# GpSimd adds the biases to the sublayers' inputs, ScalarE makes softplus before it copies B and C, and VectorE takes a quarter of the scalings in the state recurrence

### Which function is being tuned?

```python
x = layernorm(x + ((v * streams[0]).transpose(0, 2, 1) @ w_out + b_out))   # sublayer 0
x = layernorm(x + (xhat * gamma + beta))                                  # sublayer 1
x = layernorm(x + (bitlinear(h, w2) + b2))                                # sublayer 2
# sublayer 3, the recurrence: d_inner = 256, 16 states
u, res = silu((x @ W_in)[..., :d_inner]), (x @ W_in)[..., d_inner:]
delta = softplus(u @ W_delta + b_delta)
Bm, Cm, A = u @ W_B, u @ W_C, -exp(A_log)
def step(h, inp):
    d_t, B_t, C_t, u_t = inp
    h = exp(d_t[..., None] * A) * h + d_t[..., None] * B_t[:, None, :] * u_t[..., None]
    return h, einsum('bdn,bn->bd', h, C_t)
x = layernorm(x + ((ys + u * D_param) * silu(res)) @ W_out)
x = layernorm(x + (einsum('bqhe,hed->bqd', attended, Wo) + bo))           # sublayer 4
```

### Which lines change?

1. `added` on TensorE becomes one product with the identity. The sum of input and bias is made by GpSimd beforehand, in SBUF (`biased`, 128 x 512 floats), for four sublayers. In sublayers 1 and 2 TensorE and PSUM drop out of it: VectorE reads GpSimd's sum from SBUF, and in sublayer 2 ScalarE's copy of the sum falls away too.
2. In the recurrence ScalarE makes the two steps of softplus (Exp, Ln) before it copies B and C from PSUM, where they stood behind those copies.
3. The transposed delta*u goes to banks 0 and 1 in place of 2 and 3; ScalarE scales the first state straight from PSUM, and copies it to SBUF after that.
4. `VE_STATES`: the scalings of 4 of the 16 states of a lane are made by VectorE, one instruction of 128 x 1024 in place of four by ScalarE, placed behind the scan two states before.
5. The table `LANE_RUNS` is made anew for all five engines (not shown).

```diff
--- before.py
+++ after.py
@@ -98,6 +98,7 @@
     LANES = 2
     WB = 4
     XT_TURNS = 6
+    VE_STATES = [(2, 6, 10, 14), (4, 8, 12, 15)]
     SUMS_BY = [('PDADPDPD', 'PDADPDAD'), ('PDADPDAD', 'PDADPDPD')]
     SLACK = -2.0 ** -20
     HC_COLS = H * C
@@ -293,12 +294,12 @@
 
         TURNS = dict(
             x_loaded=16, ctx_loaded=16, mask_loaded=16, stored=16, x_ready=6, turned=14, xT_ready=9,
-            u_ready=6, conv0=2, v1_ready=1, y_ready=1, v3_ready=1, o_ready=5, var_ready=14, rstd_ready=14,
+            u_ready=6, conv0=2, v1_ready=1, y_ready=1, v3_ready=1, o_ready=4, var_ready=14, rstd_ready=14, xb_ready=4,
             s_ready=9, l_ready=9, p_ready=9, pT_ready=1, q_ready=5, qT_ready=5, h_ready=4, hpre_ready=4,
             g_ready=8, silu_u=2, silu_r=2, d_ready=2, bc_ready=2, delta_ready=2, bc_sb=2,
-            bc_out=16, C_even=128, C_odd=128, dA_ready=16, dz_ready=16, dbu_done=16, scan_done=16,
-            hc_done=16, y_acc=17, yg_ready=1, k_ready=5, ksq_ready=2, kn_ready=1, kT_ready=1, v_ready=4,
-            v_sb=4, qsq_ready=4, xr_ready=1, sim_ready=4, sim_sb=4, wh_ready=32, wh_used=32, z_ready=8,
+            bc_out=16, C_even=128, C_odd=128, dA_ready=16, dz_ready=12, dzv_ready=4, dbu_done=16, scan_done=16,
+            hc_done=16, y_acc=17, yg_ready=1, k_ready=5, ksq_ready=2, kn_ready=1, kT_ready=1, v_ready=3,
+            v_sb=3, qsq_ready=4, xr_ready=1, sim_ready=4, sim_sb=4, wh_ready=32, wh_used=32, z_ready=8,
             g_sb=8, hw_ready=4, pair_full=18, pair_free=18, aq_ready=4, own_done=26, pn_ready=8, wT_ready=12,
             asum_ready=6, softplus_step=4, kvar_ready=1, krstd_ready=1, m_sb=2, ssq_done=4,
             rd_ready=8, wT_turned=12, at_used=12)
@@ -575,31 +576,35 @@
         MEM = dict(k=14.5, kT=32.0, v=(36.5, 38.5, 42.5), stage=4.5)
 
         LANE_RUNS = dict(
...
         def in_turn(program, lane_runs):
 
@@ -720,12 +725,11 @@
                         mm = pe.transpose(PS[s][:, bank, k * P:(k + 1) * P], of[:, k, :], ident[:])
                     mm.then_inc(G("turned", s), 1)
 
-                def added(to, of, bias):
-
-                    pe.matmul(to, ident[:], of[:].rearrange("p k d -> p (k d)"), start=True, stop=False,
+                def added(s, to, turn_of):
+
+                    w.reach(G("xb_ready", s), turn_of)
+                    pe.matmul(to, ident[:], R[s][:].rearrange("p k d -> p (k d)"), start=True, stop=False,
                               skip_group_check=True)
-                    return pe.matmul(to, ident[:], spread(bias[:], 1, NB), start=False, stop=False,
-                                     skip_group_check=True)
 
                 def hyena(s, b):
                     ps = PS[s]
@@ -757,7 +761,7 @@
                     yield 3.2
                     w.reach(G("conv0", s), 2)
                     pe.wait_ge(p_late, ALL_LATE)
-                    added(ps[:, 1, :], XI[s], b_out)
+                    added(s, ps[:, 1, :], 1)
                     yield 4
                     w.next(G("v3_ready", s))
                     for k in range(NB):
@@ -788,8 +792,6 @@
                         mm = pe.matmul(ps[:, 3, k * P:(k + 1) * P], PT[s][:, k * P:(k + 1) * P], CT[s][:],
                                        start=True, stop=True)
                     mm.then_inc(G("o_ready", s), 1)
-                    yield 3.1
-                    added(ps[:, 2, :], X[s], beta).then_inc(G("o_ready", s), 1)
 
                 def bitffn(s, b):
                     ps = PS[s]
@@ -817,11 +819,8 @@
                             mm = pe.transpose(ps[:, k, :].bitcast(BF16)[:, j * P:(j + 1) * P],
                                               HQ[s][:, k, j * P:(j + 1) * P], ident_bf[:])
                         mm.then_inc(G("turned", s), 1)
-                    yield 4.5
-                    w.next(G("qT_ready", s), 2)
-                    added(ps[:, 1, :], X[s], b2).then_inc(G("v_ready", s), 1)
                     yield 5
-                    w.next(G("qT_ready", s), NB - 2)
+                    w.next(G("qT_ready", s), NB)
                     for k in range(NB):
                         for j in range(FK):
                             mm = pe.matmul(ps[:, 0, k * P:(k + 1) * P], HT[s][:, k, j, :], q2T[:, j, :],
@@ -860,19 +859,20 @@
                     mm.then_inc(G("bc_ready", s), 1)
                     yield 2.8
                     w.next(G("delta_ready", s), 2)
-                    w.next(G("bc_sb", s))
+                    w.next(G("bc_sb", s), 2)
                     for k in range(NB):
                         for j in range(DJ):
                             at = k % 2 * DI + j * P
-                            mm = pe.transpose(ps[:, 2 + k // 2, at:at + P], DU[s][:, j, k * P:(k + 1) * P], ident[:])
+                            mm = pe.transpose(ps[:, k // 2, at:at + P], DU[s][:, j, k * P:(k + 1) * P], ident[:])
                     mm.then_inc(G("turned", s), 1)
                     for n in range(NS + 1):
                         if n < NS:
                             yield (3.7, 4.0)[s] + n
-                            w.next(G("dz_ready", s))
-                            if n == 0:
-                                w.next(G("xT_ready", s))
+                            if n in VE_STATES[s]:
+                                w.next(G("dzv_ready", s))
                             else:
+                                w.next(G("dz_ready", s))
+                            if n >= 1:
                                 w.next(G("scan_done", s))
                             for j in range(DJ):
                                 for k in range(NB):
@@ -881,6 +881,8 @@
                             mm.then_inc(G("dbu_done", s), 1)
                         if n >= 1:
                             yield (4.2, 4.8)[s] + n
+                            if n == 1:
+                                w.next(G("xT_ready", s))
                             w.next(G("hc_done", s))
                             for k in range(NB):
                                 for j in range(DJ):
@@ -1013,7 +1015,7 @@
                     yield 10 + off
                     scores(0)
                     yield 10.5 + off
-                    added(ps[:, 3, :], X[s], a_bo)
+                    added(s, ps[:, 3, :], 4)
                     due = None
                     for u in range(2 * NB):
                         if u + 1 < 2 * NB:
@@ -1192,9 +1194,6 @@
                             yield 4
                         turned(s, HT[s][:, k].rearrange("p a b -> p (a b)"),
                                ps[:, k, :].bitcast(BF16)[:, 0:F], "qT_ready")
-                    yield 4.6
-                    w.reach(G("v_ready", s), len(GROUPS) + 1)
-                    copy(R2[s][:].rearrange("p k d -> p (k d)"), ps[:, 1, :], G("v_sb", s))
 
                 def scan(s, b):
                     ps = PS[s]
@@ -1218,17 +1217,17 @@
                                                    bias=m_bdelta[:, j:j + 1])
                         ins.then_inc(G("softplus_step", s), 1)
                     yield 2
+                    w.next(G("softplus_step", s), DJ)
+                    nc.scalar.activation(SPE[s][:], SPA[s][:], ACT.Exp, scale=-1.0).then_inc(G("softplus_step", s), 1)
+                    yield 2.2
+                    w.next(G("softplus_step", s))
+                    nc.scalar.activation(SPA[s][:], SPE[s][:], ACT.Ln, bias=1.0).then_inc(G("softplus_step", s), 1)
+                    yield 2.6
                     w.next(G("bc_ready", s))
                     copy(BCR[s][:], ps[0:2 * NS, 3, :], G("bc_sb", s))
-                    yield 2
+                    yield 2.7
                     w.next(G("bc_ready", s))
                     copy(BT[s][:].rearrange("p k n -> p (k n)"), ps[:, 0, 0:NB * NS], G("bc_sb", s))
-                    yield 2.2
-                    w.next(G("softplus_step", s), DJ)
-                    nc.scalar.activation(SPE[s][:], SPA[s][:], ACT.Exp, scale=-1.0).then_inc(G("softplus_step", s), 1)
-                    yield 2.4
-                    w.next(G("softplus_step", s))
-                    nc.scalar.activation(SPA[s][:], SPE[s][:], ACT.Ln, bias=1.0).then_inc(G("softplus_step", s), 1)
                     for n in range(NS):
                         yield 3 + n
                         if n == 0:
@@ -1242,12 +1241,21 @@
                         ins.then_inc(G("dA_ready", s), 1)
                         if n == 0:
                             yield 3.4
-                            turned(s, DUT[s][:].rearrange("p (a b) c -> p a (b c)", a=2), ps[:, 2:4, :], "xT_ready")
+                            w.next(G("turned", s))
+                            w.next(G("bc_sb", s), 2)
+                            for k in range(NB):
+                                ins = nc.scalar.activation(DZ[s][:, 0, k, :], ps[:, k // 2, k % 2 * DI:(k % 2 + 1) * DI],
+                                                           ACT.Identity, scale=BT[s][:, k, 0:1])
```

(68 more changed lines are left out.)

### Where does the old version spend its time?

How to read it: one execution, slowest core, us unless ns; L and a number is a source line. 1 busy time by engine, 2 the same in 40 slices (tenths; PEclk the granted TensorE clock), 3 DMA queues, 4 the chain that set the end, 5 groups by cost and what they waited for, 6 DMA issues and landing times.

```text
span 1086.6 us, 13799 instructions
## 1 busy us (share of the span) xinstructions
PE 816.7 (75%) x4536; PEld 591.9 (54%) x4536; DVE 768.4 (71%) x1635; ACT 697.3 (64%) x2068; POOL 298.3 (27%) x175
## 2 busy tenths in 40 slices
PE   1769485677898788988786775766688889988882
PEld 1547244566565546566555454455556664565562
DVE  1167845777755558899989677657865556999994
ACT  1423559997667665896754357678665777796660
POOL 3021102776455401000011213437554541000000
PEclk9888696988989888999999786789988999989997
DMA  8200001221100000000100001122210000000000
GB/s 239 60 1 2 0 25 49 78 78 59 49 1 1 1 0 1 18 1 1 27 1 10 1 22 30 40 60 76 71 39 1 0 1 1 1 1 1 1 1 21
DMA packets 27250, 29.06 MB, mean 27 GB/s; under 512 B 7220, under 2 KB 17194, under 8 KB 27178
## 3 DMA queue, kind: packets, MB, share of 16 engines
q1 hardware_dynamic: 25208, 26.20, 8.3%
q10 hardware_dynamic: 1970, 1.97, 0.6%
HBM read 26.33 MB, written 1.84 MB: 26 GB/s over the span
## 4 chain that ended last, share of the span: by engine, by line
DVE 35%; PE 30%; ACT 17%; issue 6%; POOL 6%; DMA 1%; POOLq 0%; DVEq 0%; ACTq 0%
DVE mem L1786 10%; ACT mem L1310 7%; POOL mem L1846 5%; DVE mem L1610 5%; DVE mem L1769 5%; ACT mem L1354 4%; PE ps L879 2%; PE ps L984 2%; PE ps L932 2%; PE ps L1105 2%; PE ps L1058 2%; DVE x L1414 2%; PE ps L846 2%; PE ps L888 1%; PE ps L1007 1%
## 5 line engine op out<-in xcount | busy, mean ns | idle before, releaser
L1826 POOL TENSOR_TENSOR rs<-ve,minus_half 128x4 f32<-128x4 f32 (+1 forms) x56 | 88.5, 1580 | 536.0 <-DVE ve L1407 422.2
L1610 DVE TENSOR_TENSOR_SCAN mem<-mem,ps 128x1024 f32<-128x1024 f32 x64 | 145.2, 2281 | 65.1 <-PE ps L879 64.8
L1846 POOL TENSOR_TENSOR mem<-mem 128x1024 f32<-128x1024 f32 x64 | 151.7, 2379 | 141.8 <-DVE mem L1610 129.0
L1105 PE MATMUL ps<-ident,mem 128*128 128x128 f32 x1024 | 140.6, 288 | 42.3 <-DVE mem L1786 37.8
L1786 DVE SCALAR_TENSOR_TENSOR mem<-mem 128x1024 f32<-128x1024 f32 x128 | 161.0, 1281 | 14.3 <-ACT mem L1354 11.8
L1354 ACT ACTIVATE mem<-mem 128x32 f32<-128x32 f32 x768 | 167.0, 314 | 3.7 <-PE ps L1105 3.7
L1105 PEld LDWEIGHTS ps<-ident,mem 128*128 128x128 f32 x1024 | 119.1, 148 | 82.5 <-DVE mem L1786 65.1
L1136 ACT ACTIVATE mem<-ps 128x1024 f32<-128x1024 f32 (+6 forms) x128 | 94.1, 748 | 108.2 <-PE ps L1058 52.5
L1310 ACT ACTIVATE mem<-ps,mem,rs 128x77 f32<-128x77 f32 x256 | 102.3, 437 | 45.3 <-DVE mem L1663 45.3
L1240 ACT ACTIVATE mem<-mem,m_A 128x511 f32<-128x511 f32 x128 | 84.1, 711 | 48.6 <-DVE mem L1610 46.6
L879 PE MATMUL ps<-ident,mem 128*128 128x128 f32 x512 | 79.3, 307 | 42.8 <-DVE mem L1610 26.4
(11 more groups left out here) (237 smaller groups left out, 1331.1 us busy)
## 6 DMA issues: line engine op xcount, KB each, us to landing
mem<-bc_rows SPq DMA_DIRECT2D x64, 256.0 KB, 3.3
mem<-in_x_dram SPq DMA_DIRECT2D x4, 256.0 KB, 3.0
mem<-key_rows SPq DMA_DIRECT2D x2, 512.0 KB
out_dram<-x SPq DMA_DIRECT2D x4, 256.0 KB, 2.3
mem<-in_mask_BxSxS_ik_dram SPq DMA_DIRECT2D x4, 154.0 KB, 3.1
mem<-n_L_ffn_expert_down_dram SPq DMA_DIRECT2D x1, 512.0 KB
mem<-in_L_xattn_Wo_dram SPq DMA_DIRECT2D x1, 512.0 KB
mem<-in_L_xattn_Wv_dram ACTq DMA_DIRECT2D x1, 512.0 KB
```

What stands on the lines that cost most here:

```text
L1105: mm = pe.matmul(ps[:, e // 4, (e % 4) * P:(e % 4 + 1) * P], WH[s][:, (k * PH + h) % WB, e * P:(e + 1) * P], ident[:], start=(h == 0 and e ...
L1610: nc.vector.tensor_tensor_scan((HS, TU)[n % 2][s][:].rearrange(flat), dA[s][:, n % 2].rearrange(flat), dbu.rearrange(flat), 0.0, ALU.mult, ...
L1846: nc.gpsimd.tensor_tensor(HC[s][:, n % 2], (HS, TU)[n % 2][s][:], spread(CQ[s][:, n % 2, :], 1, DJ), ALU.mult)\
```

### How long did it take before?

| | |
|---|---|
| time before, median of 3 runs | 1079.09 us (1075.49 to 1084.47) |
| profiled execution, own time | 1088.42 us |
| its span | 1086.6 us |
| mean granted TensorE clock | 0.884 |
| PE busy | 816.7 us (75%) |
| DVE busy | 768.4 us (71%) |
| ACT busy | 697.3 us (64%) |
| POOL busy | 298.3 us (27%) |

### What was expected?

The prediction took ScalarE as the fullest engine of the first pass's recurrence (70.14 of 80 us). It summed gains of 10 + 5 + 3 + 2 - 1 = 19 us to 1060 us, between 1039 and 1081 us.

### What happened to the run time?

The edit saved 3.3% of the run time.

The kernel after takes 1045.04 us (median of 4 runs, 1042.55 to 1047.48), the kernel before 1081.78 us beside it (1075.49 to 1084.53). The ratio is 0.9668, 95% interval 0.9615 to 0.9722: 3.3% faster, about 36 us.

What follows compares the result with a forecast made beforehand.

Steps and rivals of the forecast that it cites:

- moving a quarter of the scalings: Recurrence: ScalarE falls from 2.99 to 2.57 us a state, VectorE rises from 2.27 to 2.57; about 10 us, then 5.
- 2.9 us a state instead of 3.2: First-pass recurrence: both engines balanced but neither kept full, so 32 x 0.3 = about 10 us gained.
- Softplus ahead of the copies, and the first state scaled from PSUM: Before the recurrence: softplus 1 us a pass, first state from PSUM another; 3 us over both passes.
- The biases on GpSimd: Sublayers: TensorE loses products and ScalarE four copies, 2 us of it on the path; GpSimd has room for 16 additions.
- 1 for delays: GpSimd's 16 additions can delay a reciprocal root now and then, at most 1 or 2 us in all.
- 24 lost TensorE products of 0.59 us: TensorE's lost products: 14 us of busy time, in stages where TensorE is not full.
- The forecast's way to slower, 1095 us: Recurrence: VectorE's scalings hold back the other lane's scans while the new order shifts lanes; 0.3 us a state, 20 us more.
- the forecast had 1.22: Recurrence: one 128x1024 scaling product on VectorE, taken as the 1.22 us of the experts' sums, in every fourth state.

### Why was the prediction right in direction and range, and what it mis-sized?

Forecast were 1060 us within 1039 to 1081 us; measured were 1045.04 us against 1081.78. The gain, 36 us, is nearly twice the 19 us of the forecast.

The main cause of the 36 us: the change took work and waits off ScalarE, in two places, and a new order of the lanes let both count. With the old code in the new order, ScalarE is busy 90.47 of 95 us of the first recurrence; there the new code shortens the way from first to last scan by 11.6 us over both passes. Ahead of the first scan it saves 13.8 us, most of it by softplus that no longer stands behind waiting copies. The remaining 8 us between these two profiles lie in other sublayers and were not traced to a part of the change. In these runs the new code is 35.7 us faster than the old in the new order, and 33.3 us in an order in which the steps of both lanes are simply sorted by the nominal clock that the kernel gives each step (there 7.0 us between the scans and 15.3 us ahead of them).

In the new order the parts measure 16.5 us (VectorE's scalings given back to ScalarE: 1061.55 us), 16.1 us (softplus put behind the copies again: 1061.15 us) and 4.7 us, not clear of noise (biases back on TensorE: 1049.71 us). These kernels ran in other sessions than the kernel after; by the ratios to the kernel before beside each the three are 14, 13 and 2 us. So each of the first two is worth 13 to 16 us. That the medians add up to about the whole (37 us) is partly luck: the ratios add up to 29 of 33.5 us.

1. The forecast read ScalarE as the fullest engine of the recurrence, and balanced its 2.99 us a state against VectorE's 2.27 by moving a quarter of the scalings, for 10 us in the first pass and 5 in the second. Right in mechanism and size: 14 to 16.5 us, of which 7.5 and 3.2 us are seen between the first and last scan. With the scalings given back, VectorE waits 27.2 us for transposes in the first recurrence, 6.3 us with them on VectorE. The expected 2.9 us a state instead of 3.2 are what the first pass takes in the new order (91.1 against 99.2 us for the 31 steps between 32 scans). But the 3.2 came from the middle of the recurrence of the kernel before; over all of it that kernel takes 112 us, 3.6 a state, a difference that belongs to the order. The forecast also did not see that GpSimd's products would slow down beside VectorE's scalings, to about 3.3 from 2.37 us, so that GpSimd is nearly full as well.

2. Softplus ahead of the copies, and the first state scaled from PSUM, were given 3 us together. This term of the sum was mis-sized, and it is the main reason why the forecast is 15 us too high: softplus alone measured 13 to 16 us. The forecast charged about the copies' own duration (0.59 and 0.22 us). What the change removed was the wait in front of them: ScalarE's instructions run in the order of its program, the copies wait for TensorE's products of B and C, and softplus, whose input was ready (done at 147.81 us in the first pass), stood behind that wait, in both lanes. In the first pass Exp began 8.7 us earlier on the clock of the trace (149.35 against 158.09 us), 5.6 us earlier counted from the end of the sublayer ahead. Some 10 us are seen in the traces, over both passes, between that end and the first scan; for the rest no cause was found. The first state from PSUM was not measured by itself.

3. The biases on GpSimd were given 2 us less 1 for delays. The measured 2 to 4.7 us have an interval that reaches zero, so nothing here speaks against it. One reading under it was wrong: the forecast counted 24 lost TensorE products of 0.59 us, 14 us. Each product stands in the trace as two records, and 48 records are gone (64 with the identity before, 16 after); TensorE's busy time fell by 21.8 us. As TensorE was not full in these stages, that did not enter the sum.

4. The forecast gave the new table of lane runs no term of its own. By itself it has none that can be told: the old code in the new order takes 1080.76 us, ratio 0.9978 (0.9953 to 1.0002). But it is the condition for the rest. The new code in the old order takes 1091.16 us, ratio 1.0076 (1.0044 to 1.0108), slower than the kernel before. In that order one lane runs several states ahead alone; ScalarE falls from 70.14 to 57.62 busy us of 80, and waits 22.9 us for scans where it waited 10.6. The forecast's way to slower, 1095 us, had VectorE's scalings between the scans together with a shift by the new order. The number came close, but the mechanism was half wrong: it is the old order that is slow and the new one that kept the loss away, and the scalings held ready scans back by only 4.6 us in all. What makes the rest of the loss is open. The placing of the new steps in the old order was only tried in one way.

### What carries over to other kernels?

Whether a relief of the fullest engine pays can depend on the order of independent work: here the same code gained 33 to 36 us in two orders that keep both lanes in the recurrence, and lost 8 us in one that does not. So judge an order of the lanes and a move of work between engines together. And look on each engine for ready work that stands in its program behind an instruction that waits: it costs the wait of that instruction and not only its duration. Here that was 13 to 16 us for copies of 0.59 and 0.22 us.

### What did the runs show of the hardware that was not expected?

GpSimd's product of 128 x 1024 slows when it starts beside a VectorE product of two SBUF operands. The timeline of the kernel after, VectorE:

```profile
176.15 1.20 DVE L1624 TENSOR_TENSOR mem<-mem 128x1024 f32<-128x1024 f32 x1
```

and GpSimd:

```profile
176.31 3.25 POOL L1880 TENSOR_TENSOR mem<-mem 128x1024 f32<-128x1024 f32 x1 [4.75 <-DVE mem L1618]
```

Against the product's median of 2.37 us that is 0.88 us more. Of the 64 products 17 took 3.25 to 3.36 us, each of them beside such a VectorE product; the other 47 took at most 2.40 us. VectorE's scalings in turn took 1.20 to 2.03 us, median 1.43 us, where the forecast had 1.22. With the scalings on ScalarE no product of GpSimd took longer than 2.39 us, although the scans ran beside it; a scan reads one operand from SBUF and one from PSUM. The Trainium skill, "GPSIMD Engine Reference", section Specifications, says that GpSimd's SBUF interface is shared with VectorE, with contention for instructions of two SBUF inputs; the trace agrees. It is part of why GpSimd, at 79.64 of 90 us, is nearly as full as the other two after the change: eight slow products, some 7.6 us, lie in that stretch, and ten products in a row, from 198.48 us on, took 26.57 us.

Each switch between Exp and Ln on ScalarE costs a table load of 1.28 us in the timelines above, also where the two stand right behind each other. The Trainium skill, "ScalarE: Activation LUTs", section What ACT_TABLE_LOAD costs, states 1283 ns for the load itself; the trace agrees. The same sentence adds a drain of about 1380 ns to every switch; here no such pause is seen: the activation ahead ends at 148.04 us, the load starts at 148.06 and the next activation at 149.35 us.
